# Expert phase of a decoder layer: turning fp32 expert weights and x on TensorE, and splitting them into fp16 parts from PSUM

### What does this kernel compute?

```python
q = jnp.einsum('btd,ed->bte', hidden_states, W_q)
q = q.reshape(b, t, 2, h, n).transpose(2, 0, 1, 3, 4)
sim = jnp.einsum('pbthn,hkpn->pbthk', q, keys)
scores_xy, idx_xy = jax.lax.top_k(sim, K)
...
scores, pk = jax.lax.top_k(all_scores, K)
indices = jnp.take_along_axis(all_idx, pk, axis=-1)
de = down_embed[indices]
ue = up_embed[indices]
w = jax.nn.silu(jnp.einsum('btd,bthkd->bthk', hidden_states, de) * jax.nn.softmax(scores, axis=-1))
experts_states = jnp.einsum('bthk,bthkd->btd', w, ue)
dense = jnp.einsum('bti,di->btd', jax.nn.silu(jnp.einsum('btd,id->bti', hidden_states, W_up)), W_down)
return dense + experts_states
```

### What does the change do?

`w_tok` and x are turned in fp32, four 128 x 128 turns instead of eight in fp16. ScalarE writes the high part and VectorE the low part from the bank into the turned fp16 tiles, and VectorE's write frees the bank. The tiles `x_parts` and `w_parts` and their splits go away. VectorE's low part of the weights moves behind the second half of the masked products, two quarters after the sum; the low parts of x move to quarter 0 of the item before, at the turn. The identity becomes fp32, and its set-up is reordered.

```diff
@@ TensorE, make()
                 if kind == "xt":
-                    pe.wait_ge(x_lo, TT * b + i + 1)
-                    bank = bank[:].bitcast(F16)
-                    for c in range(2 * KD):
-                        mm = nc.tensor.transpose(bank[:, c * P:(c + 1) * P],
-                                                 x_parts[:, i, c // KD, (c % KD) * P:(c % KD + 1) * P], ident[:])
+                    pe.wait_ge(x_loaded, 16 * (b + 1))
+                    for c in range(KD):
+                        mm = nc.tensor.transpose(bank[:, c * P:(c + 1) * P], x_in[:, i, c * P:(c + 1) * P], ident[:])
...
                 else:
-                    pe.wait_ge(w_lo, QS * b + i + 1)
-                    bank = bank[:].bitcast(F16)
-                    for c in range(2 * QT):
-                        mm = nc.tensor.transpose(bank[:, c * P:(c + 1) * P],
-                                                 w_parts[:, i % 2, c // QT, (c % QT) * P:(c % QT + 1) * P], ident[:])
+                    pe.wait_ge(w_ready, QS * b + i + 1)
+                    for c in range(QT):
+                        mm = nc.tensor.transpose(bank[:, c * P:(c + 1) * P], w_tok[:, i % 2, c * P:(c + 1) * P], ident[:])
@@ ScalarE, empty()
-                    ins = nc.scalar.copy(x_t[:, p, :, :, i * P:(i + 1) * P].rearrange("p h c t -> p (h c) t"),
-                                         bank[:].bitcast(F16).rearrange("p (c t) -> p c t", c=2 * KD))
+                    nc.scalar.activation(x_t[:, p, 0, :, i * P:(i + 1) * P], bank[:].rearrange("p (c t) -> p c t", c=KD),
+                                         ACT.Copy, scale=X_SCALE).then_inc(x_hi, 1)
+                    return
...
-                    ins = nc.scalar.copy(w_exp[:, i % 2].rearrange("p h c t -> p (h c t)"), bank[:].bitcast(F16))
+                    nc.scalar.activation(w_exp[:, i % 2, 0].rearrange("p c t -> p (c t)"), bank[:], ACT.Copy,
+                                         scale=X_SCALE).then_inc(w_hi, 1)
+                    return
...
-            def high_x(b, i):
...
-            def high_w(b, i):
-                act.wait_ge(w_ready, QS * b + i + 1)
-                if i >= 2 or not is_zero(b):
-                    act.wait_ge(made["wt"], QS * b + i - 1)
-                nc.scalar.activation(w_parts[:, i % 2, 0], w_tok[:, i % 2], ACT.Copy, scale=X_SCALE).then_inc(w_hi, 1)
@@ VectorE
                 elif part == 1:
                     pick_pairs(b, p, t)
+                    if turned_x:
+                        low_x(b + 1, 1 - p, 0)
                     place_second(b, t, 0)
...
-            def low_x(b, i):
+            def low_x(b, p, i):
                 dve.wait_ge(x_hi, TT * b + i + 1)
-                nc.vector.scalar_tensor_tensor(out=x_parts[:, i, 1], in0=x_in[:, i], scalar=X_SCALE, in1=x_parts[:, i, 0],
-                                               op0=ALU.mult, op1=ALU.subtract).then_inc(x_lo, 1)
+                ts = slice(i * P, (i + 1) * P)
+                nc.vector.scalar_tensor_tensor(out=x_t[:, p, 1, :, ts], in0=turn_ps[:].rearrange("p (c t) -> p c t", c=KD),
+                                               scalar=X_SCALE, in1=x_t[:, p, 0, :, ts], op0=ALU.mult,
+                                               op1=ALU.subtract).then_inc(emptied["xt"], 1)
...
             def low_w(b, i):
                 dve.wait_ge(w_hi, QS * b + i + 1)
-                nc.vector.scalar_tensor_tensor(out=w_parts[:, i % 2, 1], in0=w_tok[:, i % 2], scalar=X_SCALE,
-                                               in1=w_parts[:, i % 2, 0], op0=ALU.mult, op1=ALU.subtract).then_inc(w_lo, 1)
+                nc.vector.scalar_tensor_tensor(out=w_exp[:, i % 2, 1].rearrange("p c t -> p (c t)"), in0=turn_ps[:],
+                                               scalar=X_SCALE, in1=w_exp[:, i % 2, 0].rearrange("p c t -> p (c t)"),
+                                               op0=ALU.mult, op1=ALU.subtract).then_inc(emptied["wt"], 1)
...
             def step(b, p, first, last):
                 for s in range(QS):
                     keep_half(b, p, s, 0)
                     low_hid(b, s)
-                    if s >= 1:
-                        low_w(b, s - 1)
+                    keep_half(b, p, s, 1)
+                    if s >= 2:
+                        low_w(b, s - 2)
                     elif not first:
-                        low_w(b - 1, QS - 1)
-                    keep_half(b, p, s, 1)
+                        low_w(b - 1, QS + s - 2)
                     weigh_quarter(b, p, s)
...
                     if s < 3:
-                        choose(s + 1, b, p, 1)
+                        choose(s + 1, b, p, 1, s == 0 and not last)
...
-                    if s in (3, 4) and not last and not (isinstance(b, int) and b == B - 2):
-                        low_x(b + 2, s - 3)
+                    if s == 0 and not last:
+                        low_x(b + 1, 1 - p, 1)
@@ GpSimd, add_heads()
                 if i >= 2 or not is_zero(b):
-                    pool.wait_ge(w_lo, QS * b + i - 1)
+                    pool.wait_ge(made["wt"], QS * b + i - 1)
```

More of the change, by code:

```diff
@@ L1242, in expert_phase @@
         w_ffn = sb("w_ffn", [P, 2, 2, 2, 2 * D], F16)
-        ident = sb("f_ident", [P, P], F16)
+        ident = sb("f_ident", [P, P])
         iota = sb("iota", [P, NK])
@@ L1250, in expert_phase @@
         x_res = sb("f_x_res", [P, TT, D])
-        x_parts = sb("f_x_parts", [P, TT, 2, D], F16)
         x_t = sb("f_x_t", [P, 2, 2, KD, L], F16)
@@ L1278, in expert_phase @@
         w_tok = sb("w_tok", [P, 2, QE])
-        w_parts = sb("w_parts", [P, 2, 2, QE], F16)
         w_exp = sb("w_exp", [P, 2, 2, QT, P], F16)
@@ L1291, in expert_phase @@
         stage_loaded = [sem(f"stage_loaded{i}") for i in range(4)]
-        stage_hi, stage_lo, x_hi, x_lo, hid_ready, hid_lo, w_hi, w_lo = (
-            sem(f"f_{n}") for n in ("stage_hi", "stage_lo", "x_hi", "x_lo", "hid_ready", "hid_lo", "w_hi", "w_lo"))
+        stage_hi, stage_lo, x_hi, hid_ready, hid_lo, w_hi = (
+            sem(f"f_{n}") for n in ("stage_hi", "stage_lo", "x_hi", "hid_ready", "hid_lo", "w_hi"))
         w_loaded, x_loaded, res_loaded, out_stored, set_up = (
@@ L1394, in load_x @@
                 if not is_zero(b):
-                    sp.wait_ge(x_lo, TT * b)
+                    sp.wait_ge(made["xt"], TT * b)
                 sp.dma_start(x_in[:], args["x2"][b]).then_inc(x_loaded, 16)
@@ L1422, in _ @@
             load_ffn(0, 1)
-            sp.wait_ge(set_up, 6)
+            sp.wait_ge(set_up, 3)
             for c in range(KD):
@@ L1454, in _ @@
         def _(pe):
-            pe.wait_ge(set_up, 12)
+            pe.wait_ge(set_up, 2)
             def product(out, lhs, rhs, chunks, start, stop):
@@ L1484, in make @@
                 elif kind == "reach":
+                    if is_zero(b):
+                        pe.wait_ge(set_up, 12)
                     pe.wait_ge(hot_ready, 2 * (TT * b + i + 1))
@@ L1648, in high_piece @@
                 nc.scalar.activation(pieces[n][1][:, 0], stage(n), ACT.Copy, scale=W_SCALE).then_inc(stage_hi, 1)
[L1650 to L1653, removed]
             for _, kind, _, i in first_plan:
+                if (kind, i) == ("q", 0):
+                    for n in range(EARLY):
+                        high_piece(n)
                 if kind == "reach":
@@ L1660, in _ @@
                     empty(kind, 0, 0, i)
-            for i in range(TT):
-                high_x(1, i)
             def step(b, p, first, last):
@@ L1670, in step @@
                     early, middle, late = extra.get(s, (None, None, None))
-                    if s >= 1:
-                        high_w(b, s - 1)
-                    elif not first:
-                        high_w(b - 1, QS - 1)
                     for slot, kind, off, i in plan:
@@ L1677, in step @@
                             empty(kind, b + off, (p + off) % 2, i)
-                    if s in (3, 4) and not last and not (isinstance(b, int) and b == B - 2):
-                        high_x(b + 2, s - 3)
                     silu_quarter(b, s)
@@ L1694, in _ @@
             steps(act, step)
-            high_w(B - 1, QS - 1)
             for i in (QS - 2, QS - 1):
@@ L1852, in shift_mean, with choose @@
                                         ALU.mult, ALU.mult).then_inc(shift_ready, 1)
-            def choose(part, b, p, t):
+            def choose(part, b, p, t, turned_x=False):
                 if part == 0:
@@ L1882, in low_w @@
                 dve.wait_ge(w_hi, QS * b + i + 1)
-                nc.vector.scalar_tensor_tensor(out=w_parts[:, i % 2, 1], in0=w_tok[:, i % 2], scalar=X_SCALE,
-                                               in1=w_parts[:, i % 2, 0], op0=ALU.mult, op1=ALU.subtract).then_inc(w_lo, 1)
-            dve.wait_ge(set_up, 12)
+                nc.vector.scalar_tensor_tensor(out=w_exp[:, i % 2, 1].rearrange("p c t -> p (c t)"), in0=turn_ps[:],
```

(21 more changed lines are left out.)

### What did one profiled run look like?

One profiled execution on the slowest core, in us unless ns is written; L12 is line 12 of the kernel. 1 busy time (PEld: TensorE's weight loads), 2 busy tenths in 40 slices (PEclk: granted clock), 3 DMA queues, 4 the chain that ended last, 5 costly groups with the idle time before them and its releaser, 6 DMA issues. The chain is left out here.

```text
span 4797.7 us, 73001 instructions
## 1 busy us (share of the span) xinstructions
PE 4158.3 (87%) x25600; PEld 2795.7 (58%) x25600; DVE 4116.8 (86%) x5612; ACT 2526.6 (53%) x4854; POOL 3280.6 (68%) x1560
## 2 busy tenths in 40 slices
PE   4889989888989998589999966899998989998898
PEld 3666666666666666456666643555555555555554
DVE  4999999999999998656666668999899999999996
ACT  3666666666666666445555543444444444444443
POOL 2999999999999999523333334666666666666665
PEclk8999999999999999899999988999999999999999
DMA  2111111111111111112121231222222222222221
GB/s 103 45 49 49 50 49 50 49 50 49 50 49 50 49 45 45 71 36 76 54 80 54 76 126 64 82 84 87 86 91 88 84 93 84 84 91 86 84 80 66
DMA packets 88996, 328.25 MB, mean 68 GB/s; under 512 B 9538, under 2 KB 10306, under 8 KB 86340
## 3 DMA queue, kind: packets, MB, share of 16 engines
q1 hardware_dynamic: 88644, 323.38, 19.6%
HBM read 289.27 MB, written 34.08 MB: 67 GB/s over the span
## 5 line engine op out<-in xcount | busy, mean ns | idle before, releaser
L621 POOL TENSOR_TENSOR h<-u,b_all 128x1024 f32<-128x1024 f32 x512 | 1196.8, 2363 | 12.4 <-PE y_acc L328 12.4
L437 ACT ACTIVATE decay<-delta,a_neg 128x256 f32<-128x256 f32 x2048 | 853.2, 463 | 650.4 <-DVE h L552 521.5
L328 PE MATMUL y_acc<-h,ident 128*128 128x256 f32 x4096 | 990.9, 393 | 126.5 <-POOL h L630 85.8
L328 PEld LDWEIGHTS y_acc<-h,ident 128*128 128x128 f32 x4096 | 787.3, 196 | 292.0 <-POOL h L630 100.1
L545 DVE TENSOR_TENSOR_SCAN decay<-decay,h 128x1024 f32<-128x1024 f32 x320 | 731.0, 2284 | 26.3 <-ACT decay L437 26.3
L1980 POOL TENSOR_TENSOR act_w<-act_w 128x1024 f32<-128x1024 f32 x128 | 315.7, 2466 | 621.3 <-ACT act_w L1635 621.3
L1184 POOL TENSOR_TENSOR e<-e,inv 128x1024 f32<-128x1024 f32 x128 | 242.3, 1893 | 528.9 <-DVE inv L1064 528.9
L630 POOL TENSOR_TENSOR h<-h,c_all 128x1024 f32<-128x1024 f32 x192 | 465.6, 2425 | 82.0 <-DVE h L545 81.8
L1970 POOL TENSOR_TENSOR ex<-exp_xy 128x2048 f32<-128x2048 f32 x128 | 487.5, 3809 | 1.2 <-issue 1.2
L40 PE MATMUL front<-x_t,w_in 128*128 128x256 f16 x3072 | 385.7, 286 | 107.2 <-DVE conv L497 61.8
L545 DVE TENSOR_TENSOR_SCAN h<-decay,h 128x1024 f32<-128x1024 f32 x192 | 438.2, 2282 | 31.6 <-ACT decay L437 30.8
(11 more groups left out here) (200 smaller groups left out, 7143.1 us busy)
## 6 DMA issues: line engine op xcount, KB each, us to landing
w_ffn<-w_ffn_parts SPq DMA_DIRECT2D x128, 1024.0 KB, 5.0
b_all<-bc SPq DMA_DIRECT2D x64, 512.0 KB, 3.8
c_all<-bc SPq DMA_DIRECT2D x64, 512.0 KB, 4.7
x_stage<-in_x_t SPq DMA_DIRECT2D x16, 512.0 KB, 5.5
x_tok<-in_x_tok SPq DMA_DIRECT2D x16, 512.0 KB, 3.5
x<-x_tok SPq DMA_DIRECT2D x16, 512.0 KB, 2.7
ctx_t<-in_ctx_t SPq DMA_DIRECT2D x16, 512.0 KB, 6.0
x_in<-x SPq DMA_DIRECT2D x16, 512.0 KB, 5.4
```

The source lines that it names most:

```text
L328: mm = nc.tensor.matmul(y_acc[m // 2 % 2][:, m % 2, :], ident[:], h[:, h_slot(p, unit), s, :], start=False, stop=(unit % 8 == 7 and s == H ...
L437: last = nc.scalar.activation(decay[unit % NDECAY][:, s, :], delta[:, p, m, :], ACT.Exp, scale=a_neg[:, m, s0 + s:s0 + s + 1])
L621: nc.gpsimd.tensor_tensor(h[:, h_slot(p, unit)], ub, b_all[:, s0:s0 + HS, :], ALU.mult).then_inc(bu_ready, 1)
```

### How fast was the old version?

| | |
|---|---|
| median of 3 runs | 4791.78 us (4786.3 to 4792.28) |
| the profiled execution | 4799.56 us |
| its span | 4797.7 us |
| busy share of the span | TensorE 87%, VectorE 86%, GpSimd 68%, ScalarE 53% |
| granted TensorE clock, mean | 0.955 |

### What did the forecast say?

VectorE was taken to set the pace, TensorE's own work being a floor 9% below. VectorE's savings were capped by TensorE's wait, 166 us over 128 quarters; about 70%, 117 us, gave 4675 us, range 4630 to 4730.

### What happened to the run time?

The kernel now needs 3.4% less time.

The kernel after took 4629.68 us (median of 4 runs, 4626.41 to 4632.2), the kernel before 4792.03 us beside it (4786.3 to 4795.06): a ratio of 0.9664, 95% interval 0.9652 to 0.9676, 162 us less. That is 0.3 us under the low end of the predicted range.

What follows compares the result with a forecast made beforehand.

Steps and rivals of the forecast that it cites:

- the sizes, 1976 and 677 ns: Expert phase, VectorE: the weights' low part took 1976 ns, hid_parts', already reading PSUM, 677; so 110 x 1.30 = 143 us less.
- VectorE sets the pace: Expert phase: TensorE waits 143.0 us in 1600 at the masks for VectorE's products; its own work is a floor 9% below.
- The cap and the 70%: Expert phase: gain capped by TensorE's wait at the masks, 166 us over 128 quarters; about 70% taken, 117 us.
- The wait for the high part: VectorE's low part of the weights: 62.1 us of waiting for w's high part goes, moved to two quarters after the sum.
- x's part: VectorE's low parts of x, 1287 ns each with the operand in SBUF: 27 x 0.61 = 16 us less in 1600.
- The loss at the turn of x: Turning bank, freed by VectorE after ScalarE: costs TensorE and VectorE 1 to 2 us in x's turning quarter, 16 times.
- The turns and ScalarE: TensorE per quarter: eight fp16 turns, 0.65 us, become four fp32, about 0.53, no change; ScalarE loses its 1024-wide copy.
- ScalarE is not on the path: Expert phase: ScalarE keeps one conversion, loses the 1024-wide copy and does not set the time; no size given.

### Why the direction and the mechanism were right and the size fell short

**The main cause.** The kernel became 162 us faster (4792 to 4630 us) because VectorE's low-part operation of the experts' weights, once in each of the 128 quarters, no longer reads both operands from SBUF and so no longer waits for GpSimd. With nothing but the address of its fp32 operand put back from the PSUM bank to a tile in SBUF, all else as in the kernel after, the operation went from 682 to 2084 ns and the kernel from 4630 to 4787 us: 157 of the 162 us. The 5 us that were left are no more than the earlier start of the products: the first ones with the dense down weights begin 71.6 us after the phase's first instruction in that run too, against 79.1 in the kernel before. GpSimd's own speed is not the cause, as its product beside the operation took 3642 ns there and 3640 in the kernel after.

**How the operation is held up.** In that run it began 0.71 us into a GpSimd product of 3.63 us and ended 0.54 us after it, 3.46 us long; with the operand in PSUM it took 0.68 us in the middle of the same kind of product. The prediction had the sizes, 1976 and 677 ns, from the trace, but named no cause for the difference. The Trainium skill, "SBUF — State Buffer", section "Who interferes with whom", says that "a DVE instruction with two SBUF inputs contends with a GpSimd instruction that reads SBUF", and that one with a single SBUF input outside certain modes does not; both runs agree.

**VectorE sets the pace: right.** The prediction took TensorE's wait for VectorE at the masks as the thing to win. Two further copies of the 682 ns operation from the bank, 175 us of VectorE's work that GpSimd does not hold up, cost 108 us, so VectorE's time does count, at 0.62 us for each us. A part of that is the turning bank, which the longer work frees later: TensorE's matmuls waited 17.2 us in 1400 for it at the turn of x, 3.8 without the copies. After the change VectorE waits for TensorE's masks (89.2 us in 105 quarters) longer than TensorE waits for VectorE there (43.0 us).

**The cap and the 70%: the step that was mis-sized.** The prediction held TensorE's own work constant, capped the gain by its idle time (166 us over 128 quarters) and took 70%, 117 us. TensorE's busy time from 3000 to 4400 us (the number behind the length), in 96 quarters before and in 105 after:

```profile
3000.00:4400.00 1400.00, 1266.12 (x7969) 735.91 (x7968) 1299.10 (x2305) 624.32 (x769) 881.80 (x408) 0.99 0.26 86
```

```profile
3000.00:4400.00 1400.00, 1347.95 (x8156) 802.15 (x8154) 1255.21 (x2507) 555.82 (x706) 936.01 (x445) 1.00 0.28 94
```

It was idle 133.9 us before and 52.1 after, 1.39 and 0.50 us a quarter, which makes 115 us over 128: close to the 117, though the 70% was an assumed share and the closeness is in part luck. But its work was no constant. Its busy time fell from 13.19 to 12.84 us a quarter, 45 us over 128, though the products are the same and the turns give only 6 of it; the prediction had put this term at nothing. One place where it shows is the twelve matmuls of the dense down weights that come just behind the masks, 276.5 / 96 = 2.88 us a quarter before and 289.9 / 105 = 2.76 after:

```profile
L40 PE MATMUL out_ps<-w_ffn,hid_parts 128*128 128x512 f16 x1152 | 276.5, 392 | 0.0
```

```profile
L40 PE MATMUL out_ps<-w_ffn,hid_parts 128*128 128x512 f16 x1258 | 289.9, 380 | 0.0
```

In the kernel before, TensorE's timeline shows what a long wait did to them (this wait is mostly a pause of 3.16 us of VectorE's for which the trace shows no releaser):

```profile
3627.18 1.03 PE L1521 MATMUL reach_ps<-spread,reach_t 96*128 96x512 bf16 x2 [3.69 <-DVE act_w L1814]
3628.00 1.06 PE L1506 MATMUL f_turn_ps<-f_ident,w_parts 128*128 128x128 f16 x8
3628.86 3.39 PE L40 MATMUL out_ps<-w_ffn,hid_parts 128*128 128x512 f16 x12
3632.08 0.60 PE L1521 MATMUL reach_ps<-spread,reach_t 96*128 96x512 bf16 x2
```

and these stretches show the granted clock behind the wait and later (the third column from the end):

```profile
3627.10:3629.50 2.40, 2.32 (x12) 1.44 (x13) 2.40 (x5) 0.33 (x1) 0.82 (x1) 0.50 0.00 0
...
3632.20:3635.00 2.80, 2.80 (x26) 2.33 (x24) 2.64 (x16) 1.80 (x1) 0.92 (x1) 1.00 0.61 149
```

After 3.69 us of waiting the clock was granted at 0.50, the 1.2 GHz level; the masks took 1.03 us instead of 0.60 and the down products 3.39 instead of 2.75. With VectorE shorter the waits at the masks are fewer and shorter (79 in 1400 us before, 3.7 us at the longest; 31 after, 2.0). The granted clock stood at 0.50 for 41.0 of the 1400 us before and for 3.4 after, and at that level the dense products started every 427 ns instead of every 216. An estimate from these figures, with half of such a stretch lost: 27 us over 128 quarters before, 2 after. So about 25 of the 45 us are the clock, by this estimate; what the rest consists of is not shown. So the gain was 115 us of TensorE's idle time and 45 us of its busy time, 160 together, and 7 us at the start of the phase, which the sum had left out. That is 5 us more than the 162 measured; half a quarter more or less in the stretch would move the sum by 8 us. The measured gain lies just under the cap of 166, but not as the cap meant it: about a third of the idle time stayed (0.50 of 1.39 us a quarter), and the busy time made up for it.

**The wait for the high part: counted, but worth nothing by itself.** The prediction added 62 us of VectorE's waiting for ScalarE's high part to what VectorE loses. With the operation moved behind the second half of the masked products in the kernel before, and nothing else changed, that wait fell from 54.8 to 18.8 us in 1400, the operation grew from 1973 to 2117 ns, and the kernel stayed at 4799 us against 4794. Of the 36 us, 14 went into the longer operation, which was then held up longer, and 29 into waits of VectorE for TensorE's masks that the kernel before hardly had.

**x's part: right.** The prediction had x's low parts 16 us shorter in 1600. With x's operand alone put back into SBUF its operation took 1155 instead of 678 ns, and the kernel 14 to 20 us more. The parts do not add up: with the weights' operand alone put back only 5 us of the gain were left, where x's part and the earlier start would make 21 or more.

**The loss at the turn of x: too large.** The prediction allowed 1 to 2 us in 16 quarters for the bank that VectorE now frees. From 3000 to 4400 us of the kernel after, TensorE's matmuls waited 3.8 us and its weight loads 9.7 us for the release in 13 items, at most 0.8 us each time, and VectorE 0.8 us in all for x's high part.

**The turns and ScalarE.** Four fp32 turns cost 0.61 us a quarter against 0.65 for eight in fp16 (0.53 had been predicted): as good as no change. "ScalarE is not on the path" held for its shorter conversion, but it is not free of the path: one further copy of 0.58 us by ScalarE, which nothing read, between the turn and VectorE's operation cost 49 us. Of these, VectorE's wait for the hand-over (51.2 us in 102 quarters instead of 20.2 in 105) is one part; the down products behind the masks also grew again, from 380 to 401 ns a matmul.

**What stays open.** The 179 us of VectorE's work that the operand in SBUF adds (128 x 1.40) cost 157 us, the 175 us of unhindered work 108. The clock is the likely reason: it stood at 0.50 for 71.7 of 1400 us in the run with the held-up operations and for 17.1 in the other, which by the estimate above is 48 against 11 us over 128 quarters, 37 of the 49 us between them. No run holds the clock fixed, so this stays an estimate. The operation with its address put back was also 0.11 us longer than in the kernel before (2084 against 1973 ns), so the 157 us are not to the microsecond what the operand cost there. The lag of two quarters was not tried without the new turn.

### What carries over to other kernels?

Where VectorE sets the pace and GpSimd is busy, look for VectorE operations whose mean is far above that of the same form with a PSUM operand: here the surplus was waiting, and an operand that passes through PSUM anyway can be read there. A cap on the gain taken from the idle time of the next engine leaves out what that engine's clock loses by its waits; add what its work behind long waits costs beyond its usual length. An engine that is half idle is still on the path where its operation stands between two others in every round.

### What did the runs show of the hardware that was not expected?

- The hold-up is by whole instructions: in the 600 us from 3200 to 3800 us of the two runs with the weights' operand in SBUF, every such operation longer than 0.72 us ended 0.53 to 0.56 us after the end of the GpSimd product it had met, whatever was left of that when it started, so it took from 0.68 us (GpSimd idle, or just ending) to 3.46 us. The Trainium skill, "SBUF — State Buffer", section "Summary: rules for kernel authors", has it that the second to issue fully blocks until the first finishes; these runs agree, with VectorE as the second. With GpSimd as the second the kernel before agrees as well: where x's low part had begun 0.16 us ahead of GpSimd's product `hot_y`, it took 0.68 us and the product 2.73 us instead of 2.35.
- Moving the operation by 1.3 us within VectorE's order changed its length (1973 to 2117 ns) and not the kernel's time.
- Turning 128 x 512 fp32 values in fp32 took TensorE 0.61 us a quarter, no more than turning them as two fp16 halves, 0.65 us.
